# Window attention and convolution in strips: the order of TensorE's work inside a strip is changed

## The diff under test

On TensorE the nine taps, before one series behind the first feed-forward, come in three pieces: taps 0 to 2 of the order after the second scores, 3 to 6 after the second values, 7 and 8 after the first feed-forward, with the bank's and the input's waits ahead of the first piece. The next strip's first score projection stands between the two attention halves, with a wait for the second transposed probabilities, and the two halves of `convolved` change places. On VectorE the moments and the variance of the second half stand behind the first maxima and subtraction. On ScalarE the sum for the gate stands between the two copies of row sums, and the second values behind both exponentials. The operations themselves, their number and their shapes are unchanged.

```diff
--- before.py
+++ after.py
@@ -641,12 +641,13 @@
                 values(0, c0)
                 if since >= 2:
                     columns(0, c2)
+                if following is not None:
+                    gap_sum(s, c0)
+                if since >= 2:
                     columns(1, c2)
                 exponentials(0, c0)
+                exponentials(1, c0)
                 values(1, c0)
-                exponentials(1, c0)
-                if following is not None:
-                    gap_sum(s, c0)
                 relu(c0)
                 transposed(0, c0)
                 transposed(1, c0)
@@ -746,13 +747,12 @@
 
             def strip(n1, par, s, following, since=2, until=2):
                 c2, c1, c0, _ = counts(v, n1)
+                maxima(0, c0)
+                shifted(0, c0)
                 if since >= 1:
                     moments(1, 1 - par, c1)
-                maxima(0, c0)
-                shifted(0, c0)
+                    variance(1, c1)
                 maxima(1, c0)
-                if since >= 1:
-                    variance(1, c1)
                 shifted(1, c0)
                 denominators(0, c0)
                 denominators(1, c0)
@@ -929,18 +929,20 @@
                     components(0)
                     components(1)
                 scores(1, c0)
+                for a in range(2):
+                    p.wait_ge(s_sub[0][a], c0)
+                p.wait_ge(x_in[par], loaded(p, c0, par))
+                p.sem_inc(ready, 1)
+                convolve(taps_order[0:3], par)
                 p.wait_ge(v_ok[0], c0)
                 project_values(1, c0)
+                convolve(taps_order[3:7], par)
                 if since >= 2:
                     for r in range(2):
                         p.wait_ge(z_ok[r], c2)
                 if since >= 1:
                     feed_forward(0)
-                for a in range(2):
-                    p.wait_ge(s_sub[0][a], c0)
-                p.wait_ge(x_in[par], loaded(p, c0, par))
-                p.sem_inc(ready, 1)
-                convolve(taps_order, par).then_inc(c_ps, 1)
+                convolve(taps_order[7:9], par).then_inc(c_ps, 1)
                 p.wait_ge(v_ok[1], c0)
                 transpose_probs(0, c0)
                 for a in range(2):
@@ -949,15 +951,16 @@
                     feed_forward(1)
                 p.wait_ge(h_ok, c0)
                 transpose_probs(1, c0)
-                p.wait_ge(p_ok[0], c0)
-                convolved(0)
                 if since >= 1:
                     p.wait_ge(h2_ok[0], c1)
                 convolved(1)
+                p.wait_ge(p_ok[0], c0)
+                convolved(0)
                 attended(0, c0)
-                attended(1, c0)
+                p.wait_ge(p_ok[1], c0)
                 if until >= 2:
                     project_scores(0, cn)
+                attended(1, c0)
                 token_major(0, c0)
                 if until >= 2:
                     if since >= 1:
```

## What the kernel has to compute

```python
qw, kw, vw = (to_windows(q), to_windows(k), to_windows(v))      # windows of 8 x 8 pixels
attn = jax.nn.softmax(jnp.einsum('ntc,nsc->nts', qw, kw) * SCALE, axis=-1)
ow = jnp.einsum('nts,nsc->ntc', attn, vw)
attn_out = conv1x1(from_windows(ow, B, H, W), out_w, out_b) * gate   # gate from the mean of x
ms = relu(conv3x3(x, ms1_w) + ms1_b)                            # 64 -> 32 channels, nine taps
x1 = x + attn_out + conv1x1(ms, ms2_w, ms2_b)
t = layernorm(x1 over channels) * ln_g + ln_b
out = x1 + gelu(t @ fc1_w.T + fc1_b) @ fc2_w.T + fc2_b
```

## Baseline

| what | us |
|---|---|
| time, median of 3 runs | 4466.82 (4457.54 to 4479.71) |
| the profiled execution's own time | 4459.82 |
| its span | 4458.0 |
| TensorE matmul busy | 3879.2 (87%) |
| VectorE busy | 3232.3 (73%) |
| ScalarE busy | 2920.5 (66%) |
| GpSimd busy | 2773.4 (62%) |
| TensorE busy from 1000 to 2000 us | 916.90 |
| VectorE, ScalarE, GpSimd busy in the same stretch | 815.77, 744.20, 743.54 |

### Profiler output for the unedited kernel

One profiled execution on the slowest core, in us unless ns is written; L12 is line 12 of the kernel. 1 busy time (PEld: TensorE's weight loads), 2 busy tenths in 40 slices (PEclk: granted clock), 3 DMA queues, 4 the chain that ended last, 5 costly groups with the idle time before them and its releaser, 6 DMA issues. The chain is left out here.

```text
span 4458.0 us, 227797 instructions
## 1 busy us (share of the span) xinstructions
PE 3879.2 (87%) x99554; PEld 2433.7 (55%) x99554; DVE 3232.3 (73%) x12790; ACT 2920.5 (66%) x4823; POOL 2773.4 (62%) x1847
## 2 busy tenths in 40 slices
PE   0799999999999999989999999899999996267998
PEld 0455555555555555555555555555555554146665
DVE  0588888888888888878878888888888885055333
ACT  4677777777777777767777777766666664003444
POOL 2477777777777777767777777677777776000000
PEclk9999999999999999999999999999999998667999
DMA  9333333333333333323333333222222222945999
GB/s 305 94 100 100 100 98 100 100 100 93 100 100 100 98 100 97 102 85 103 100 96 100 98 100 103 72 64 66 63 63 63 63 62 86 290 157 194 340 340 336
DMA packets 385448, 549.64 MB, mean 123 GB/s; under 512 B 28305, under 2 KB 242609, under 8 KB 383089
## 3 DMA queue, kind: packets, MB, share of 16 engines
q1 hardware_dynamic: 382416, 521.97, 37.8%
q10 hardware_dynamic: 288, 13.11, 1.4%
q0 software_dynamic: 1792, 0.52, 0.2%
HBM read 358.27 MB, written 176.16 MB: 120 GB/s over the span
## 5 line engine op out<-in xcount | busy, mean ns | idle before, releaser
L733 DVE SCALAR_TENSOR_TENSOR act_h<-bank,rstd,ffn_b 128x64 f32<-128x64 f32 x4096 | 808.8, 275 | 477.6 <-PE bank L799 477.0
L519 POOL TENSOR_TENSOR rstd<-vare,minus_half 128x16 f32<-128x16 f32 x256 | 744.4, 2908 | 564.6 <-DVE vare L724 564.6
L799 PE MATMUL bank<-xt,conv_w 64*32 64x512 f32 (+1 forms) x18432 | 1068.1, 595 | 20.1 <-issue 18.9
L533 POOL TENSOR_TENSOR act_f<-act_h 128x1024 f32<-128x1024 f32 x256 | 599.5, 2364 | 312.5 <-ACT act_h L630 312.5
L799 PEld LDWEIGHTS bank<-xt,conv_w 64*32 64x32 f32 x18432 | 426.6, 106 | 556.8 <-issue 543.1
L711 DVE BATCH_NORM_STATS2 stats<-x1t 128x6 f32<-128x64 f32 x4096 | 543.0, 211 | 102.6 <-ACT x1t L625 98.9
L612 ACT ACTIVATE hid<-bank,conv_b 128x512 f32<-128x512 f32 x256 | 161.9, 684 | 679.9 <-PE bank L799 679.9
L533 POOL TENSOR_TENSOR x1f<-x1t 128x1024 f32<-128x1024 f32 x256 | 600.1, 2364 | 0.0
L523 POOL TENSOR_TENSOR prob<-prob,rden 128x512 f32<-128x512 f32 x512 | 517.4, 1038 | 17.1 <-DVE rden L704 17.1
L799 PE MATMUL bank<-ffn_w,x 64*64 64x64 f32 x16384 | 313.9, 221 | 87.3 <-issue 86.6
L799 PEld LDWEIGHTS bank<-xw,g 64*64 64x64 f32 x16384 | 278.9, 136 | 182.9 <-issue 182.4
(11 more groups left out here) (144 smaller groups left out, 6696.6 us busy)
## 6 DMA issues: line engine op xcount, KB each, us to landing
xt<-in_x SPq DMA_DIRECT2D x624, 256.0 KB, 2.9
out<-stage SPq DMA_DIRECT2D x256, 512.0 KB, 8.0
xg<-in_x SPq DMA_DIRECT2D x384, 256.0 KB, 2.9
mode_columns<-zs SPq DMA_DIRECT2D x512, 80.0 KB
work<-mode_columns SPq DMA_DIRECT2D x40, 1024.0 KB, 10.8
xs<-in_x SPq DMA_DIRECT2D x8, 4096.0 KB, 20.8
w<-in_w ACTq DMA_DIRECT2D x2, 6400.0 KB, 55.2
xt<-in_x SPq DMA_DIRECT2D x8, 384.0 KB, 3.1
```

Of the source, the lines that this page charges most:

```text
L519: pool.tensor_tensor(rstd[:, q], vare[:, q], minus_half[:], ALU.pow).then_inc(rstd_ok[q], 1)
L533: pool.tensor_tensor(dst[:, k], src[:, 0], src[:, 1], op).then_inc(done[k], 1)
L733: last = v.scalar_tensor_tensor(out=act_h[:, q, h, a * C:a * C + C], in0=bank[B_F[q][a]][:, h * C:h * C + C], scalar=rstd[:, q, h, a:a + 1 ...
L799: return p.matmul(o, l, r, start=start, stop=stop, skip_group_check=True)
```

## Expected

The prediction took TensorE to bound the 128 strips, busy 917 of 1000 us. From 4467 us it took 100 us for issue gaps and added 13 us for waiting taps: 4380 us, 8 times in 10 between 4280 and 4490 us.

## On the chip

The kernel now needs 2.6% less time.

The changed kernel takes 4353.17 us (median of 4 runs, 4351.41 to 4360.95), against 4473.26 us (4 runs) of the kernel before on the same chip: ratio 0.974, 95% interval 0.9708 to 0.9771. That is 120 us less, where 87 us less were forecast; 4353 us lies inside the range of 4280 to 4490 us.

The account below looks back on a forecast made before the run.

Parts of the forecast that it names:

- the "issue" gaps inside series without a semaphore: TensorE's idle time inside long series of 64-column matmuls, read as instructions arriving too late: about 65 us in 34.7 strips.
- Over half of the 42.5 us per 1000 us of values and feed-forward goes: TensorE's idle time before values and feed-forward: over half was to go, about 0.8 us a strip, 100 us.
- The scores' gaps stay: TensorE's idle time before the scores, 22.9 us per 1000 us: little was to go, as ScalarE's copies also hold them.
- The first taps wait about 0.1 us a strip for the subtraction: TensorE's first tap waits for the first shifted scores; with the moments moved behind them, perhaps 0.1 us a strip, 13 us.
- The last input piece, issued later, is still early enough: Issued some 7 us ahead of the next score projection instead of 15, enough for a 2.9 us landing and window copies.
- the sum: The forecast time: 4467 - 100 + 13 = 4380 us.
- The way to the other side: Score projection or scaling waits 1 us a strip, issue gaps only move: about 4570 us; slower by over 0.5%: 0.17.

## Looking back

### Why the time fell, and where the prediction was right and wrong

**The main cause.** TensorE ran short of instructions in the dense run of 64-column matmuls (scores, row sums, scores, values, feed-forward), and the taps, which need few instructions a microsecond, now stand inside that run. Before, 161 of 177 gaps of over 0.35 us in the strips from 150 to 3450 us (193 of 217 us) ended 1.1 to 1.65 us behind the landing of a 16 KB block of instructions, and 157 of the 160 steps from one of them to the next were a multiple of 256 instructions, within three. With the change the idle time ahead of values and feed-forward fell from 42.5 to 1.3 us per 1000 us, and all gaps of the strips from 255.6 to 123.9 us; the kernel became 120 us faster (4473.26 to 4353.17 us, ratio 0.974). With all else changed and only the taps put back in one series the gaps returned and the ratio to the kernel before was 1.0038, so nothing else in the change wins time by itself. That blocks are what is late is read from times and positions in the trace and not from a run that changes the supply; two kernels with more instructions could not isolate it, because the cut matmuls were slower by themselves, but the one with 192 more a strip inside the taps had no more idle time (237.4 us).

**The condition.** Splitting the taps wins only together with VectorE's move. The first taps need the bank of the first scores, and so the subtraction. With the moments left ahead of the first maxima, and all else as changed, the taps waited 63.4 us per 1000 us for it and the kernel took 4623.26 us (ratio 1.0364); with the taps split in the kernel before and nothing else changed it took 4604.1 us (1.0341). Between the changed kernel and the one with the moments left, the strips of the two traces lie 272 us apart: 215 us are more gaps, and 58 us are a longer time with a matmul at work, at a mean granted clock of 0.952 where it was 0.966. The length of the moments times the strips, 2.12 x 128 = 271 us, gives the same number by chance, as the wait was 2.00 us in the strip shown by the trace and the gaps in front of the taps grew by 220 us over all strips.

Point by point:

- *TensorE bounds the strips, and the "issue" gaps inside series without a semaphore are late instructions.* Right; 91% of the gaps end behind the landing of a block of instructions. (The stretch of 1000 us held 35.0 strips, 5040 matmuls of the taps at 144 a strip, where 34.7 was written; it changes nothing.)
- *Over half of the 42.5 us per 1000 us of values and feed-forward goes, 0.8 us a strip, 100 us.* The mechanism was right and the term too small: 41.2 of 42.5 us went, which is 1.15 us a strip (41.2 / 35.8 strips), or about 147 us; added up over all strips it is 150 us (151.5 to 1.9 us).
- *The scores' gaps stay, as ScalarE's copies hold them too.* They stayed (22.9 to 21.7 us), but the reason was not the main one: 18.4 of the 21.7 us are "issue", and before the change the gap at 1517.14 us stood within the series, ended 1.3 us behind the landing of a block and followed 18 matmuls that had their data. The piece of the stream from the attention to the second scores is as dense as it was.
- *The first taps wait about 0.1 us a strip for the subtraction, 13 us, since the moments moved.* Right: subtraction and second scores end within 0.1 us of each other, and no wait on VectorE is listed ahead of the taps. How much hung on this move was not priced: without it the kernel takes some 270 us more.
- *The last input piece, issued later, is still early enough.* This step failed in part. The prediction held 7 us ahead of the next score projection to be enough for the piece and the window copies. GpSimd's copies into windows did not wait for input before; afterwards they wait 67.5 us per 1000 us, so GpSimd's sums and differences end later, and TensorE's row sums wait for them. With the taps alone put back behind the first feed-forward both waits were gone (none for input, 1.1 us per 1000 us ahead of the row sums). The lines from GpSimd's waits after:

```profile
POOL xw L527 <- DMA xt<-in_x: 38.0, 19, 3.5
POOL xw L527 <- issue: 29.5, 16, 3.5
```

  The row sums' idle time went from 1.0 to 11.9 us per 1000 us, over all strips from 6.8 to 31.6 us: a cost of 25 us that the sum did not hold, in a place that it did not name. The full account of the strips is then 150 us won at values and feed-forward, 11 us at the taps, 25 us lost at the row sums and 4 us in small places, which makes 132 us less idle time; and 26.5 us more with a matmul at work, a term that the sum put at nothing and whose cause stays open. That is 105 us in the two profiled executions, where the sum had 87; the medians lie 120 us apart.
- *The way to the other side: late feed-forward, late input, gaps moved elsewhere.* The feed-forward's scaling did not hold TensorE, and the gaps did not move to the attention (0.2 us per 1000 us). The real danger was another: with the moments left ahead of the first maxima the kernel was 3.6% slower than before.

### What to carry to other kernels

Gaps of TensorE inside a series of equal short matmuls, put down to "issue" and a multiple of a constant number of instructions apart (256 here), are a matter of instructions per microsecond over some microseconds: place the long matmuls between the short series, not behind them. When work is pulled forward on one engine, look at what the other engine does just ahead of the value it needs: here 2.12 us of moments in the wrong place turned 2.6% faster into 3.6% slower. And an issue of a load that hangs on a moved group moves with it; follow it through every engine up to where it is used.

### What was not expected of the hardware

- In the 128 strips before the change a block of 256 instructions came into use 1.2 to 1.65 us after its packet had landed wherever TensorE stood waiting for it, and one packet started for each block that TensorE began, half of them within 1.2 us of its first instruction. With a packet of 1.06 us this makes an estimate of some 3.7 us from block to block (1.2 + 1.06 + about 1.4 us); 29 times two gaps stood one block apart, and their ends lay 3.9 us apart at the least. A dense series does 128 instructions (64 loads and 64 matmuls of 64 columns) in 1.16 us.
- Cutting the 16 row-sum matmuls of 512 columns in four, without another column, cost 2.4 us on a series of 1.9 us.
- VectorE's first subtraction of variance parts, 16 elements wide, takes 0.18 us in one half and, in the strip below, 2.22 us in the other. It ends as GpSimd's two-input operation ends (1507.35 and 1507.30 us):

```profile
1505.13 2.22 DVE L717 TENSOR_TENSOR dmean<-stats 128x16 f32<-128x16 f32 x1
```

```profile
1502.60 4.70 POOL L533 TENSOR_TENSOR act_f<-act_h 128x1024 f32<-128x1024 f32 x2
```

The Trainium skill, "Advanced Engine Details and Errata", section "GPSIMD Details", has GpSimd share a read and a write interface with VectorE, in conflict with VectorE instructions of two SBUF inputs; these rows agree. So do all strips of both traces: of the 512 such subtractions and sums of variance parts in each trace, 126 before the change and 129 after it take over 0.5 us (up to 2.39 us), and each of these ends 0.04 to 0.05 us behind GpSimd's `act_f` operation, while of the 769 shorter ones only two lie beside `x1f` or `act_f` of GpSimd for more than 0.15 us. No run moved one of the two to test it.
